# Splitting quantised MLP activations into fp16 parts before the transpose, and transposing by DMA

### What does this kernel compute?

```python
def absmax_quant(x):                      # per token
    gamma = max(abs(x), axis=-1)
    x_hat = clip(x * 128 / gamma, -128 + eps, 128 - eps)
    return x_hat * gamma / 128

def bitlinear(x, w):                      # weights become -1, 0, 1 times one scale
    return einsum('bsd,od->bso', absmax_quant(layer_norm(x)), ternarize(w))

h = gelu(bitlinear(x, w_fc))              # 512 -> 2048
out = x + bitlinear(h, w_proj)            # 2048 -> 512
```

### What does the change do?

The split happens before the transpose, in token layout, on whole tiles of 128x2048: ScalarE casts `hq` to fp16 in `hi_n`, VectorE subtracts into `lo_n`. These are new views of the scan's buffers `hh` and `pp`. Two DMA transposes per tile, issued by SyncE, write `hi` and `lo`. `transpose_h` is gone, and the order of VectorE, ScalarE and SyncE changes with it.

```diff
+        hi_n = hh[:, :, :].rearrange("p r t -> p (r t)").bitcast(F16).rearrange("p (r f) -> p r f", r=2)
+        lo_n = pp[:, :, :].rearrange("p r t -> p (r t)").bitcast(F16).rearrange("p (r f) -> p r f", r=2)
...
             def _(sp):
...
-                for i in range(TILES):
+                def turn(i):
+                    if i >= 2:
+                        sp.wait_ge(o_full, i - 1)
+                    sp.wait_ge(hi_h_done, i + 1)
+                    sp.dma_start(hi[:, i % 2].rearrange("p (q t) -> p q t", t=P), hi_n[:, i % 2], transpose=True).then_inc(hi_turned[i], 16)
+                    sp.wait_ge(lo_h_done, i + 1)
+                    sp.dma_start(lo[:, i % 2].rearrange("p (q t) -> p q t", t=P), lo_n[:, i % 2], transpose=True).then_inc(lo_turned[i], 16)
+
+                def store(i):
                     for j, (_, cols) in enumerate(out_pieces(i)):
                         sp.wait_ge(res_done, i + j + 1)
                         sp.dma_start(out_t[:, i, cols], xo[:, i, cols]).then_inc(out_done, 16)
+
+                turn(0)
+                turn(1)
+                turn(2)
+                store(0)
+                turn(3)
+                for i in range(1, TILES):
+                    store(i)
...
-                def hi_h(i, k):
-                    t = t_of["h", i, k]
-                    act.wait_ge(t_full, t + 1)
-                    nc.scalar.activation(hi[:, i % 2, k * 512:(k + 1) * 512], bank(t), ACT.Copy).then_inc(hi_done, 1)
+                def hi_h(i):
+                    act.wait_ge(hq_ready, 2 * i + 2)
+                    if i >= 2:
+                        act.wait_ge(hi_turned[i - 2], 16)
+                    nc.scalar.activation(hi_n[:, i % 2], hq[:, i % 2], ACT.Copy).then_inc(hi_h_done, 1)
...
-                for k in range(NB):
-                    gelu(3, k)
-                    hi_h(0, k)
-                    if k == 1:
-                        signs_on_act(act, CG + 2, raw[CG + 2])
+                gelu(3, 0)
+                hi_h(0)
+                gelu(3, 1)
+                signs_on_act(act, CG + 2, raw[CG + 2])
+                gelu(3, 2)
+                gelu(3, 3)
                 centre(3)
+                hi_h(1)
                 square(1)
-                for i in range(1, TILES):
-                    for k in range(HT):
-                        hi_h(i, k)
-                        if i + 1 < TILES and k == 1:
-                            square(i + 1)
+                hi_h(2)
+                square(2)
+                hi_h(3)
+                square(3)
...
                 def project(i, k):
...
-                    pe.wait_ge(hi_done, t_of["h", i, k] + 1)
-                    pe.wait_ge(lo_done, t_of["h", i, k] + 1)
+                    if k == 0:
+                        pe.wait_ge(hi_turned[i], 16)
+                        pe.wait_ge(lo_turned[i], 16)
...
                 for k in range(NB):
                     z(3, k)
-                    transpose_h(0, k)
                 for i in range(TILES):
                     for k in range(HT):
                         project(i, k)
-                        if i + 1 < TILES:
-                            transpose_h(i + 1, k)
...
-                def low_h(i, k):
-                    low_part(t_of["h", i, k], hi[:, i % 2, k * 512:(k + 1) * 512], lo[:, i % 2, k * 512:(k + 1) * 512])
+                def low_h(i):
+                    dve.wait_ge(hi_h_done, i + 1)
+                    if i >= 2:
+                        dve.wait_ge(lo_turned[i - 2], 16)
+                    nc.vector.scalar_tensor_tensor(lo_n[:, i % 2], hq[:, i % 2], -QB, hi_n[:, i % 2],
+                                                   ALU.max, ALU.subtract).then_inc(lo_h_done, 1)
...
                 signs_on_dve(dve, CG + 1, raw[CG + 1])
+                low_h(0)
                 quantise_h(1)
-                low_h(0, 0)
-                low_h(0, 1)
                 signs_on_dve(dve, CG + 3, raw[CG + 3])
-                low_h(0, 2)
-                low_h(0, 3)
+                low_h(1)
                 quantise_h(2)
-                for i in range(1, TILES):
-                    for k in range(HT):
-                        low_h(i, k)
-                    if i == 1:
-                        quantise_h(3)
-                    finish(i - 1)
-                finish(TILES - 1)
+                low_h(2)
+                quantise_h(3)
+                low_h(3)
+                for i in range(TILES):
+                    finish(i)
```

More of the change, by code:

```diff
@@ L324, in build @@
         ob = aux
+        hi_n = hh[:, :, :].rearrange("p r t -> p (r t)").bitcast(F16).rearrange("p (r f) -> p r f", r=2)
+        lo_n = pp[:, :, :].rearrange("p r t -> p (r t)").bitcast(F16).rearrange("p (r f) -> p r f", r=2)
         out_done = sem("out_done")
+        hi_h_done = sem("hi_h_done")
+        lo_h_done = sem("lo_h_done")
+        hi_turned = [sem(f"hi_turned{i}") for i in range(NT)]
+        lo_turned = [sem(f"lo_turned{i}") for i in range(NT)]
         chain = sem("chain")
@@ L350, in build @@
         RX, QX, SX, RH, SH, HSCR, HMAX2 = 14, 15, 16, 17, 18, 19, 23
-        transposed = [("x", i) for i in range(TILES)] + [("h", i, k) for i in range(TILES) for k in range(HT)]
-        t_of = {what: n for n, what in enumerate(transposed)}
-        IN_TB = TILES + HT
         OUT_CUT = D // 2
         def bank(t):
-            return tb[:, t % 2] if t < IN_TB else zb[:, (t - IN_TB) % HT]
+            return tb[:, t % 2]
         def out_pieces(i):
@@ L743, in hi_x @@
                 def hi_x(i):
-                    t = t_of["x", i]
-                    act.wait_ge(t_full, t + 1)
-                    nc.scalar.activation(xhi[:, i], bank(t), ACT.Copy).then_inc(hi_done, 1)
-                def hi_h(i, k):
-                    t = t_of["h", i, k]
-                    act.wait_ge(t_full, t + 1)
-                    nc.scalar.activation(hi[:, i % 2, k * 512:(k + 1) * 512], bank(t), ACT.Copy).then_inc(hi_done, 1)
+                    act.wait_ge(t_full, i + 1)
+                    nc.scalar.activation(xhi[:, i], bank(i), ACT.Copy).then_inc(hi_done, 1)
+                def hi_h(i):
[3 more added lines that the diff above has]
+                    nc.scalar.activation(hi_n[:, i % 2], hq[:, i % 2], ACT.Copy).then_inc(hi_h_done, 1)
                 hi_x(0)
@@ L959, in z @@
                     if k == 0:
-                        pe.wait_ge(lo_done, t_of["x", i] + 1)
-                        pe.wait_ge(hi_done, t_of["x", i] + 1)
+                        pe.wait_ge(lo_done, i + 1)
+                        pe.wait_ge(hi_done, i + 1)
                     if i > 0:
@@ L968, in z @@
                     m.then_inc(zb_full, 1)
[L970 to L981, removed]
                 def transpose_x(i):
-                    t = t_of["x", i]
-                    free_bank(t)
+                    if i >= 2:
+                        pe.wait_ge(hi_done, i - 1)
+                        pe.wait_ge(lo_done, i - 1)
                     pe.wait_ge(xq_ready, i + 1)
                     for a in range(ND):
[L988 to L997, removed]
+                        m = nc.tensor.transpose(bank(i)[:, a * P:(a + 1) * P], xq[:, i, a * P:(a + 1) * P], ident[:, :])
                     m.then_inc(t_full, 1)
@@ L1279, in quantise_h @@
                     if i >= 2:
-                        dve.wait_ge(t_full, t_of["h", i - 2, HT - 1] + 1)
+                        dve.wait_ge(hi_h_done, i - 1)
+                        dve.wait_ge(lo_h_done, i - 1)
                     for j in range(2):
@@ L1292, in low_x @@
                 def low_x(i):
-                    low_part(t_of["x", i], xhi[:, i], xlo[:, i])
-                def low_h(i, k):
-                    low_part(t_of["h", i, k], hi[:, i % 2, k * 512:(k + 1) * 512], lo[:, i % 2, k * 512:(k + 1) * 512])
+                    low_part(i, xhi[:, i], xlo[:, i])
+                def low_h(i):
+                    dve.wait_ge(hi_h_done, i + 1)
+                    if i >= 2:
+                        dve.wait_ge(lo_turned[i - 2], 16)
+                    nc.vector.scalar_tensor_tensor(lo_n[:, i % 2], hq[:, i % 2], -QB, hi_n[:, i % 2],
+                                                   ALU.max, ALU.subtract).then_inc(lo_h_done, 1)
                 def finish(i):
```

### What does the profiler show before the change?

How to read it: one execution, slowest core, us unless ns; L and a number is a source line. 1 busy time by engine, 2 the same in 40 slices (tenths; PEclk the granted TensorE clock), 3 DMA queues, 4 the chain that set the end, 5 groups by cost and what they waited for, 6 DMA issues and landing times. The chain is left out here.

```text
span 269.4 us, 4522 instructions; the slowest of 8 cores (266.2 to 269.4 us)
## 1 busy us (share of the span) xinstructions
PE 229.2 (85%) x1560; PEld 177.4 (66%) x1560; DVE 239.4 (89%) x367; ACT 193.2 (72%) x311; POOL 178.3 (66%) x189
## 2 busy tenths in 40 slices
PE   5789379887897749969989798998899998899995
PEld 5538366666797749858869697886754444555574
DVE  3579999999999997999999999999999799879441
ACT  1249149889796649999898896997905899895310
POOL 4214989998669990099998999899466994031100
PEclk9999779999999986999999999999999999999999
DMA  6899300000000002999700000000000000000201
GB/s 166 251 328 281 122 1 1 7 0 0 4 1 0 2 0 96 257 302 309 287 1 2 1 0 2 0 2 1 2 1 0 0 2 1 0 0 0 80 13 67
DMA packets 4672, 17.47 MB, mean 65 GB/s; under 512 B 1237, under 2 KB 1493, under 8 KB 2986
## 3 DMA queue, kind: packets, MB, share of 16 engines
q1 hardware_dynamic: 4650, 17.18, 20.7%
HBM read 16.09 MB, written 1.09 MB: 64 GB/s over the span
## 5 line engine op out<-in xcount | busy, mean ns | idle before, releaser
L519 POOL TENSOR_TENSOR pp<-hh,cb 128x512 f32<-128x512 f32 (+1 forms) x62 | 73.5, 1214 | 21.3 <-DVE hh L1229 20.0
L628 ACT ACTIVATE w<-dsum,neg_a 128x512 f32<-128x512 f32 x64 | 42.2, 713 | 16.8 <-DVE w L1203 13.1
L883 PE MATMUL y<-ident,pp 128*128 128x128 f32 x256 | 42.0, 282 | 10.4 <-POOL pp L519 6.6
L628 ACT ACTIVATE w<-delta,neg_a 128x512 f32<-128x512 f32 x64 | 45.1, 715 | 7.4 <-DVE hh L1229 7.2
L856 PE MATMUL dbu<-dg,dut 128*128 128x128 f32 x256 | 37.1, 297 | 10.6 <-DVE w L1203 8.6
L1229 DVE TENSOR_TENSOR_SCAN hh<-w,hst,aux 128x512 f32<-128x512 f32 (+1 forms) x40 | 42.8, 1100 | 0.8 <-POOL pp L519 0.5
L856 PEld LDWEIGHTS dbu<-dg,dut 128*128 128x128 f32 x256 | 34.0, 209 | 14.2 <-issue 7.6
L883 PEld LDWEIGHTS y<-ident,pp 128*128 128x128 f32 x256 | 27.9, 141 | 20.2 <-POOL pp L519 17.6
L1229 DVE TENSOR_TENSOR_SCAN hh<-w,hst,dbu 128x512 f32<-128x512 f32 (+1 forms) x32 | 36.8, 1190 | 0.2 <-PE dbu L864 0.2
L856 PE MATMUL aux<-dg,dut 128*128 128x128 f32 x256 | 34.0, 282 | 2.1 <-DVE w L1203 1.3
L856 PEld LDWEIGHTS aux<-dg,dut 128*128 128x128 f32 x256 | 31.9, 198 | 3.6 <-issue 3.4
(11 more groups left out here) (176 smaller groups left out, 411.7 us busy)
## 6 DMA issues: line engine op xcount, KB each, us to landing
cb<-in_w_pieces SPq DMA_DIRECT2D x4, 1024.0 KB, 10.3
cb<-c_dram SPq DMA_DIRECT2D x4, 1024.0 KB, 11.6
xl<-in_x_lead SPq DMA_DIRECT2D x4, 256.0 KB, 3.8
xo<-in_x_own SPq DMA_DIRECT2D x2, 512.0 KB, 9.7
hh<-b_dram SPq DMA_DIRECT2D x1, 1024.0 KB, 8.5
work_lead<-in_w_pieces SPq DMA_DIRECT2D x1, 1024.0 KB, 13.5
dsum<-in_w_pieces SPq DMA_DIRECT2D x1, 1024.0 KB, 16.5
xl<-in_w_pieces SPq DMA_DIRECT2D x1, 1024.0 KB, 19.2
```

Of the source, the lines that this page charges most:

```text
L519: nc.gpsimd.tensor_tensor(pp[:, r % 4, lo:hi], hh[:, r % 4, lo:hi], cb[:, n // per, n % per * CH + lo:n % per * CH + hi], ALU.mult).then_i ...
L628: nc.scalar.activation(da[:, g % DA], source, ACT.Exp, scale=neg_a[:, a, n:n + 1]).then_inc(exp_ready, 1)
L883: i = nc.tensor.matmul(y[:, t, a * P:(a + 1) * P], pp[:, r % 4, t * P:(t + 1) * P], ident[:, :], is_transpose=True, start=False, stop=(s = ...
```

### How fast was the old version?

| what | value |
|---|---|
| time, median of 3 runs | 270.75 us (270.45 to 270.85) |
| span of the profiled execution, slowest core | 269.4 us |
| spans of the 8 cores | 266.2 to 269.4 us |
| busy share: TensorE, VectorE, ScalarE, GpSimd | 85%, 89%, 72%, 66% |
| TensorE from 223.9 to 266.6 us of the span: busy | 41.95 of 42.7 us |
| granted clock of TensorE in that stretch | 1.00 |
| last product of tile 3 ends at | 266.6 us |

### What happened to the run time?

Change in run time: +3.1%.

| | before | after |
|---|---|---|
| time, median | 270.8 us (4 runs, 270.45 to 271.97) | 279.3 us (4 runs, 278.82 to 279.48) |
| ratio to before | | 1.0309, 95% interval 1.0282 to 1.0336 |
| span of the profiled execution | 269.4 us | 277.7 us |
| last product of tile 3 ends at | 266.55 us | 274.92 us |

The kernel became 8.5 us slower. The end of the last product moved by 8.4 us. The first products (`z`) of tile 3 start at 223.9 us before and at 224.0 us after, so nearly the whole loss lies between there and this end.

What follows compares the result with a forecast made beforehand. VectorE's in-order split was taken to hold back the write-backs: accumulator free at about 259.5, plus 13.8 us of products gives 273.3, with tile 3's transposes near 276 in the span (+9.5 us). Predicted 280 us, between 275 and 291.

Steps and rivals of the forecast that it cites:

- Seven microseconds of transposes leave TensorE: On TensorE in the last 43 us: sixteen fp32 transpose groups of 0.44 us go, so it could end 7.0 us sooner.
- A tile costs 8.9 us in a chain of VectorE and ScalarE, and the last low part is ready at 258.7: Split of whole tiles: maximum and scaling 4.5 us, cast 2.0, subtraction 2.4, without overlap, against 6.9 us of products.
- the other side: A faster kernel, chance 0.04: cast, subtraction and scaling at twice the speed in SBUF, ending at about 270 us.
- The write-back of tile 0 frees the accumulator at 259.5: On VectorE: write-backs stand behind the whole split, so tile 2's products get their accumulator at about 259.5 us.
- Two tiles of products take 13.8 us from there: On TensorE: products of tiles 2 and 3 end at 273.3 us against 266.6 before, +6.7 us with free transfers.
- idle time may lower the clock: On TensorE: idling before tiles 0 to 3 may lower its clock; no size given.
- The transposes of tile 3 take 9 to 10 us and add 2.7 us: On SyncE's queue behind tile 0's store: 1 MB issued at about 259.5, products start near 269, end near 276.

### Why the prediction came close, and where its sum was off

The main cause of the slowdown is the order on VectorE. All write-backs now stand behind the split of all four tiles, so the accumulator that tile 2 needs comes free at 258.7 us of the span. TensorE idles 5.2 us for it and then runs its last two tiles in 16.2 us (258.7 to 274.9; before, the last product ended at 266.6). With the eight DMA transposes left out the kernel still took 279.19 us against 279.3; with the one write-back of tile 0 moved up, ahead of the scaling of tile 3, it took 275.79 us. That move alone gives back 3.5 of the 8.5 us; with it made and the transposes left out as well, the kernel took 272.53 us, so the transfers count only behind the write-back.

Point by point:

- **Seven microseconds of transposes leave TensorE.** They did: the groups of 0.44 us are gone from the trace. Nothing of it was won: TensorE now idles 5.6 us ahead of tile 0 and 5.2 us ahead of tile 2, where it had been busy for 41.95 of 42.7 us.
- **A tile costs 8.9 us in a chain of VectorE and ScalarE, and the last low part is ready at 258.7.** Measured 8.7 us a tile (subtractions at 247.03 and 255.71) and 257.9. The casts took 1.9 us (2.0 taken) and the subtractions 2.29 us (2.4 estimated). This part held. So the case on which the other side rested, that cast, subtraction and scaling run at twice the speed, did not come about; the scaling of a tile took 1.42 us before and after.
- **The write-back of tile 0 frees the accumulator at 259.5.** Measured 258.7, and TensorE's wait names that write-back. This part held, and it is what the kernel without transposes and the kernel with the moved write-back confirm.
- **Two tiles of products take 13.8 us from there.** This step failed: they took 16.2 us. The prediction said that idle time may lower the clock but gave it no price. After 5.2 us of idling the granted clock was 0.50, the lower of its two levels, 1.2 GHz, from 258.7 to 263.0 us; an estimated half of that stretch, about 2.2 us, was lost. With 40 dummy transposes on TensorE ahead of tile 2 the kernel took 277.32 us, 2.0 us less. The Trainium skill, in "TensorE: Matmul & The Clock Gate", section "What's actually happening", has the clock set by how busy TensorE was recently. The traces agree: in the kernel before, without such gaps, the granted clock was 1.00 throughout, and in the changed kernel it was 0.50 right after both.
- **The transposes of tile 3 take 9 to 10 us and add 2.7 us (276 against 273.3).** This step failed: they added nothing. They were issued behind the store, at 259.2 us, as foreseen, but scaling a 256 KB store with its bytes made them too long. The eight transposes show 1.8 to 3.4 us each in the queue's rows, with a median of 4.4 to 4.5 us from issue to landing, and TensorE runs from tile 2 into tile 3 without a wait. The slow products of tile 2, about 9 us, helped to hide them. With the dummy transposes, on core 0, where the clock stayed up, tile 3's products started 7.5 us after the write-back of tile 0 had ended, with 0.4 us of waiting for the transfer (0.35 to 0.57 us on the seven cores whose clock stayed up). That is all that the transfers cost in that order. The Trainium skill, in "DMA: Bandwidth & Descriptors", section "Latency and other measured facts", gives 261 GB/s for a transpose with a non-contiguous middle dimension. If these are of that kind, two half-megabyte transfers would take an estimated 4.0 us by it; the trace shows a lower rate, 209 to 211 GB/s while the low parts of tiles 0, 1 and 2 were transposed.

So the forecast end of 276 us in the span, against 274.9 measured, is a sum with one term too large by 2.7 us (the transfers), one missing of 2.4 us (the slow products, about 2.2 us of it the clock), and a chain that ended 0.8 us sooner than thought. The direction and the main term, the order on VectorE, were right. The closeness of the total, 280 against 279.3 us, owes something to luck: two errors cancel, and they hang together, since the slow products hid what the transfers would have cost.

With the write-back moved up and the transposes left out, the kernel still took 272.53 us, 0.7% over the kernel before. In its trace the slowest core starts the last tile at 259.2 us (259.4 before), but takes 8.8 us for its products instead of 7.2, because the granted clock fell to 0.50 behind a wait of 2.3 us. On two cores of the same execution the clock stayed at 1.00 and tile 3 ended at 264.3 and 265.4 us, no later than the 266.5 us of the slowest core before. So this remainder is the clock's in the trace; no run took the wait itself away.

What stays open: how much an order that overlaps the cast of one tile with the maximum of the next would win was not tried.

### What carries over to other kernels?

Taking work off the engine that sets the end helps only if its inputs come sooner too: add up, engine by engine in program order, when the last tile's input is ready and when its accumulator comes free, and compare that with the products. An instruction that frees a buffer (here a 0.7 us write-back) must not stand behind the preparation of later tiles. And a wait that opens on TensorE is priced with the slow products behind it: here a gap of 5.2 us cost about 2 us more.

### What did the runs show of the hardware?

- A DMA transpose of a 128x2048 fp16 tile within SBUF occupied the queue for about 2 us and landed 4.5 us after its issue; with the write-back moved up, 2.3 us of that were TensorE's wait ahead of tile 3.
- With no store beside it, one such transpose ran at 209 GB/s (the stage of the changed kernel in which the low part of tile 0 is transposed; the last three figures are the granted clock, the DMA share and GB/s):

```profile
232.00:234.20 2.20, 0.00 (x0) 0.00 (x0) 2.17 (x2) 2.14 (x8) 0.00 (x0) 1.00 1.11 209
```

- Gaps of about 2 us ahead of products went both ways, with the same kernel and in the same execution. With the write-back moved up, all cores waited 2.2 to 2.4 us ahead of tile 3, and the granted clock fell to 0.50 on four and stayed at 1.00 on four. With the transposes left out as well, it fell on six of eight; of the two others one had waited as long, 2.3 us, and one 0.6 us. With 40 dummy transposes ahead of tile 2 it fell on the one core that idled 2.0 us and stayed at 1.00 on the seven that idled 0.7 to 1.5 us. After gaps of 5 us it was 0.50 in the profile of the changed kernel both times.
- Where the clock fell behind such a gap, the products of tile 3 took 8.7 to 8.8 us instead of 7.2.
